# Attention and mixture of experts on one core: the two blocks become one, and the first expert inputs are gathered under another condition

**Profiler page.** The page is one execution under the profiler, slowest core; times in us unless marked ns, Lnnn a source line. Parts: engine busy times, 40 slices in busy tenths (PEclk is TensorE's granted clock), DMA queues, the critical chain, the costliest instruction groups (busy, mean ns, idle before and its releaser), DMA issues.

```text
span 1021.7 us, 25287 instructions
## 1 busy us (share of the span) xinstructions
PE 909.6 (89%) x7110; PEld 697.8 (68%) x7111; DVE 701.2 (69%) x2047; ACT 520.1 (51%) x1052; POOL 402.4 (39%) x358
## 2 busy tenths in 40 slices
PE   1689999999999999999889971299999999999985
PEld 1456667666666676666567641188888888888884
DVE  4656878888888888888777746166666666666653
ACT  2255555555555555555545530155555555555553
POOL 3000121342243124313402335127766766666664
PEclk8799999999999999999989985599999999999998
DMA  6656656555555555556746342624344344344330
GB/s 180 164 159 183 191 158 171 159 172 152 164 168 159 148 164 170 163 145 169 207 141 178 99 136 100 230 43 62 44 57 63 47 56 63 47 59 56 38 40 6
DMA packets 115193, 125.31 MB, mean 123 GB/s; under 512 B 16436, under 2 KB 85812, under 8 KB 114740
## 3 DMA queue, kind: packets, MB, share of 16 engines
q1 hardware_dynamic: 90600, 107.64, 37.5%
q0 software_dynamic: 24544, 17.07, 12.0%
HBM read 77.19 MB, written 51.80 MB: 126 GB/s over the span
## 4 chain that ended last, share of the span: by engine, by line
PE 71%; issue 7%; DMA 7%; DVE 7%; POOL 3%; SPq 2%; ACT 2%; DVEq 1%; POOLq 0%; ACTq 0%
PE ab_ps L1385 18%; PE sc L936 12%; PE y_psb L1406 11%; PE x L946 5%; PE sc L902 5%; PE sc L905 4%; POOL expert_inputs L491 3%; PE x L949 2%; DMA dense<-roles 2%; PE x L1100 2%; PE x L1062 2%; DMA out_dram<-ys,result_now 2%; PE xt_ps L1395 2%; DVE negmax L621 2%; PE x L966 1%
## 5 line engine op out<-in xcount | busy, mean ns | idle before, releaser
L1256 POOL DMA_INDIRECT out_dram<-ys,result_now x142 | 227.2, 1600 | 149.1 <-DMA out_dram<-ys,result_now 57.9
L621 DVE TENSOR_REDUCE negmax<-sc 128x2 f32<-128x512 f32 (+1 forms) x384 | 245.8, 682 | 50.9 <-PE sc L936 47.0
L528 ACT ACTIVATE pk<-sc 128x512 f32<-128x512 f32 x384 | 209.0, 599 | 65.8 <-PE sc L936 60.0
L1385 PE MATMUL ab_ps<-xhl,w_now 128*128 128x512 f32 (+1 forms) x936 | 221.1, 384 | 8.2 <-DVE hT L1333 5.2
L1385 PEld LDWEIGHTS ab_ps<-xhl,w_now 128*128 128x128 f32 x936 | 163.3, 192 | 38.9 <-DVE w_now L1359 7.6
L1333 DVE SCALAR_TENSOR_TENSOR hT<-ab_ps,bias_now,sa 128x512 f32<-128x512 f32 (+1 forms) x156 | 109.3, 701 | 103.8 <-ACT sa L1302 75.3
L1302 ACT ACTIVATE sa<-ab_ps,bias_now 128x512 f32<-128x512 f32 (+1 forms) x156 | 100.8, 646 | 138.8 <-PE ab_ps L1385 135.9
L936 PE MATMUL sc<-km,dense 128*128 128x512 f32 x384 | 145.6, 460 | 24.6 <-DMA dense<-roles 24.6
L466 POOL TENSOR_SCALAR var_eps<-mean_var 128x2 f32<-128x2 f32 x32 | 6.1, 191 | 354.5 <-DVE mean_var L592 354.5
L936 PE MATMUL sc<-qm,dense 128*128 128x512 f32 x384 | 144.1, 456 | 0.0
L1406 PEld LDWEIGHTS y_psb<-w,hT 128*128 128x128 f32 x1136 | 132.7, 192 | 3.9 <-issue 1.3
(11 more groups left out here) (141 smaller groups left out, 1134.5 us busy)
## 6 DMA issues: line engine op xcount, KB each, us to landing
dense<-roles SPq DMA_DIRECT2D x256, 96.0 KB
roles<-hi SPq DMA_DIRECT2D x64, 256.0 KB
km<-roles SPq DMA_DIRECT2D x128, 96.0 KB
qm<-roles SPq DMA_DIRECT2D x128, 96.0 KB
xg<-expert_inputs SPq DMA_DIRECT2D x32, 264.0 KB, 3.0
roles<-lo SPq DMA_DIRECT2D x32, 256.0 KB
out_dram<-xs SPq DMA_DIRECT2D x32, 128.0 KB, 2.9
w<-in_dram SPq DMA_DIRECT2D x16, 256.0 KB
```

The source lines that it names most:

```text
L528: nc.scalar.activation(out.rearrange("p g q -> p (g q)"), bank2(u, b), ACT.Exp).then_inc(exp_ready, 1)
L621: reduce(dst, src, AX.X, ALU.max, negate=True).then_inc(max_ready, 1)
L1256: nc.gpsimd.indirect_dma_start(out_rows, bass.IndirectOffsetOnAxis(result_now[:, o, t:t + 1], 0), ys[:, o, t, :], None, bounds_check=TILES ...
L1385: last_i = nc.tensor.matmul(ab_ps[c % 2][ab][:, 0:n[1] * P], w1_now[:, s, wpart, ab, c * P:(c + 1) * P], xhl[:, s, xpart, 0:n[1] * P], sta ...
```

**Old kernel.**

| what | value |
| --- | --- |
| median of 3 runs | 1025.39 us (1020.77 to 1026.69) |
| profiled execution, its own time | 1023.83 us |
| its span in the trace | 1021.7 us |
| PE busy | 909.6 us (89%) |
| DVE busy | 701.2 us (69%) |
| ACT busy | 520.1 us (51%) |
| POOL busy | 402.4 us (39%) |
| chain that ended last | PE 71%, issue 7%, DMA 7%, DVE 7%, POOL 3%, SPq 2% |

**Reference program.**

```python
# x: [32, 256, 128] float32; 16 heads of 8; E = 8 experts, K = 2, F = 512
x = x + attention(layernorm(x), W_Q, W_K, W_V, W_O)      # causal, with a bias by distance
h = layernorm(x)
xn = h * rsqrt(mean(h * h) + eps) * ln_w
logits = xn @ Wg + bg
vals, idx = top_k(logits, 2)
w = softmax(vals)                                        # two experts for each of 8192 rows
out = sum over e of w[:, e] * (silu(xn @ W1a[e] + b1a[e]) * (xn @ W1b[e] + b1b[e]) @ W2[e] + b2[e])
return x + out
```

**Patch.** Both phases become one block. The buffers that the last scatters read (`pk0`, `pk1`, `xrows`, the slots) and a few tables move out of the scope of the first phase. SyncE issues four of the eight tail fills and ScalarE the other four, on its own queue. ScalarE runs one Silu on a small tile at the end of its first phase. GpSimd counts `rows_sent` up by one ahead of the second-last group of scatters, once all groups before it have landed, and by one more when every scatter, fill and empty row has landed. VectorE computes, for each of the first two slots, which of the two counts it needs: 1 if expert 0 already has more rows than the slot reaches, else 2. The gathers of slots 0 and 1 wait for that count, and slot 2 for the second.

```diff
         tables_chain = sem("tables_chain")
         x1_stored = sem("x1_stored")
         order_known = sem("order_known")
+        rows_sent = sem("rows_sent")
+        counted = sb("counted", [1, 2], fp32)
+        sent_needed = sb("sent_needed", [1, 2], i32)
...
+        blocks = ExitStack()
+        pk0 = sb("pk0", [P, 2, 2, NG, S], fp32)
+        pk1 = sb("pk1", [P, 2, 2, NG, P], fp32)
+        xrows = sb("xrows", [P, RT, 2, ROW], fp32)
+        slot_now = sb("slot_now", [P, 2, RT], u32)
+        tail_row = sb("tail_row", [1, E], i32)
+        expert_f = sb("expert_f", [1, SLOT_TILES + 3], fp32)
+        dropped = sb("dropped", [1, SLOT_TILES + 3], fp32)
+        last_slots = [sb(f"last_slots{i}", [P, 2, RT], u32) for i in range(2)]
+        nought = sb("nought", [P, 1], fp32)
...
+            def fill_tails(eng, queue, first, n):
+
+                tails = nc.values_load_multi_w_load_instructions(tail_row[0:1, first:first + n], [eng.engine], min_val=0,
+                                                                 max_val=E * REGION * CHUNK - CHUNK)[1]
+                for m, e in enumerate(range(first, first + n)):
+                    queue.dma_start(xs_dram[bass.ds(tails[m], CHUNK), :],
+                                    empty_in[e * CHUNK:(e + 1) * CHUNK, :]).then_inc(tails_filled, 16)
...
-            block = part_a.enter_context(nc.Block())
+            block = blocks.enter_context(nc.Block())
...
                 sp.wait_ge(routed, 1)
-                tails = nc.values_load_multi_w_load_instructions(tail_row[0:1, :], [sp.engine], min_val=0,
-                                                                 max_val=E * REGION * CHUNK - CHUNK)[1]
-                for e in range(E):
-                    sp.dma_start(xs_dram[bass.ds(tails[e], CHUNK), :],
-                                 empty_in[e * CHUNK:(e + 1) * CHUNK, :]).then_inc(tails_filled, 16)
+                fill_tails(sp, nc.sync, 0, E // 2)
...
 
                     rows, slots = rows_and_slots(i)
+                    if isinstance(i, int) and i == NB + 1 and h == 0:
+
+                        pool.wait_ge(scattered, 16 * 2 * RT * (NB // 2 - 2))
+                        pool.sem_inc(rows_sent, 1)
                     pool.wait_ge(slots_ready, i - 3)
                     pool.sem_inc(turn_p, 1)
                     for t in range(2 * h, 2 * h + 2):
...
                 schedule(act, iteration)
 
+                nc.scalar.activation(nought[:, :], nought[:, :], ACT.Silu)
+                act.wait_ge(routed, 1)
+                fill_tails(act, nc.scalar, E // 2, E // 2)
...
+                    if isinstance(i, int) and h == 1 and i == NB + 1:
+
+                        ts_(counted[:, :], slot_positions[:, 1:3], float(CHUNK), float(CHUNK), ALU.mult, ALU.add).then_inc(tables_chain, 1)
+                        dve.wait_ge(tables_chain, 1)
+                        ts_(sent_needed[:, :], counted[:, :], next_rows[0:1, 0:1], 1.0, ALU.is_gt, ALU.add)
...
-            block_b = part_b.enter_context(nc.Block())
-
-            @block_b.sync
+
+            @block.sync
...
                 first_tiles = tiles_of(0, 2)
 
-                sp.wait_ge(tails_filled, 16 * E)
-                sp.wait_ge(empty_filled, 16)
-                sp.wait_ge(scattered, 16 * 2 * TILES)
-                load(0, 0, 4, first_tiles[0])
-                load(0, 1, 4, first_tiles[1])
+                needed = nc.values_load_multi_w_load_instructions(sent_needed[0:1, 0:2], [sp.engine], min_val=1, max_val=2)[1]
+                for m in range(2):
+                    sp.wait_ge(rows_sent, needed[m])
+                    sp.sem_inc(turn_s, 1)
+                    load(0, m, 4, first_tiles[m])
                 sp.dma_start(w2[:, :], w2_in).then_inc(w2_loaded, 16)
                 sp.dma_start(b2[:, :], b2_in.rearrange("(a e) d -> a (e d)", a=1)
                              .to_broadcast([P, E * D])).then_inc(w2_loaded, 16)
+
+                sp.wait_ge(rows_sent, 2)
 
                 def step(j):
...
+                pool.wait_ge(scattered, 16 * 2 * TILES)
+                pool.wait_ge(tails_filled, 16 * E)
+                pool.wait_ge(empty_filled, 16)
+                pool.sem_inc(rows_sent, 1)
                 pool.wait_ge(x1_stored, 16 * NB)
                 pool.wait_ge(order_known, 1)
...
                 slot_schedule(pe, iteration)
+            blocks.close()
```

More of the change, by code:

```diff
@@ L137, in build_program @@
             maxT = sba("maxT", [4 * NG, 2, S], fp32r)
-            pk0 = sba("pk0", [P, 2, 2, NG, S], fp32)
-            pk1 = sba("pk1", [P, 2, 2, NG, P], fp32)
             oT = sba("oT", [P, 2, NC, S], fp32)
@@ L154, in build_program @@
             second = sba("second", [1, SLOT_TILES + 3], fp32)
-            dropped = sba("dropped", [1, SLOT_TILES + 3], fp32)
-            expert_f = sba("expert_f", [1, SLOT_TILES + 3], fp32)
             tile_f = sba("tile_f", [1, 2, SLOT_TILES + 3], fp32)
-            tail_row = sba("tail_row", [1, E], i32)
-            last_slots = [sba(f"last_slots{i}", [P, 2, RT], u32) for i in range(2)]
             wg = sba("wg", [P, E], fp32)
@@ L164, in build_program @@
             result_row = sba("result_row", [P, TILES, 2], u32)
-            xrows = sba("xrows", [P, RT, 2, ROW], fp32)
             xfT = sba("xfT", [P, RT * P], fp32)
@@ L177, in build_program @@
             slot = sba("slot", [P, 2, RT], fp32)
-            slot_now = sba("slot_now", [P, 2, RT], u32)
             var_now = sba("var_now", [P, RT], fp32)
@@ L233, in build_program @@
             queries_zero = [sem(f"queries_zero{m}") for m in range(2)]
-            nought = sba("nought", [P, 1], fp32)
             first_loaded = sem("first_loaded")
@@ L839, in _ @@
                 schedule(dve, iteration)
-                links = [0]
+                links = [1]
                 def link(instruction):
@@ L1238, in _ @@
                 sp.wait_ge(x1_stored, 16 * NB)
-            @block_b.gpsimd
+            @block.gpsimd
             def _(pool):
@@ L1280, in _ @@
                     j += 1
-            @block_b.scalar
+            @block.scalar
             def _(act):
@@ L1316, in _ @@
                 slot_schedule(act, iteration)
-            @block_b.vector
+            @block.vector
             def _(dve):
@@ L1370, in _ @@
                 slot_schedule(dve, iteration)
-            @block_b.tensor
+            @block.tensor
             def _(pe):
```

**Outcome.** The kernel needs nearly the same time, 0.28% less.

The changed kernel takes 1023.54 us, the median of 12 runs (1021.63 to 1029.12), against 1026.95 us for the kernel before, median of 12 (1020.77 to 1029.16). The ratio is 0.9972, 95% interval 0.996 to 0.9985: about 2.9 us faster, at least 1.5 and at most 4.1. The profiled execution took 1024.88 us and its span is 1022.8 us; before, it was 1023.83 and 1021.7. So the profiled execution of the changed kernel is slower than the one before, though the median is faster. The traces show where: attention ended later in it.

The account below looks back on a forecast made before the run. TensorE was taken to bound both phases, with the gain in the passage between them: 4.2 us from the earlier gather landing, plus at most some tenths from the Silu table load. Predicted 1020.8 us, range 1016.5 to 1024.8.

Parts of the forecast that it names:

- The passage from attention to the experts decides, and the loops keep their pace.: Between the phases: TensorE bounds both, their loops stay alone; the change acts where TensorE waits for the first expert gather.
- The wait for the fills leaves the chain, and the gather is issued 6.4 us earlier.: First gathers: need only scatters landed long before, so the gather is issued near 645.5, some 6.4 us earlier.
- The fills' bytes still have to move, so only 4.2 us come back.: DMA in the passage: 2.1 MB of fills share engines and queue; gather lands about 650.7, not 654.95, saving 4.2 us.
- The level.: Whole kernel: predicted time 1020.8 us, range 1016.5 to 1024.8.
- The end of the first block, for which ScalarE's first weights waited, is off the path.: ScalarE after the first phase: weights waiting for the block's end at 649.22 come earlier, off the path.
- The Silu table load, moved into ScalarE's idle time, saves some tenths.: ScalarE: the 1.28 us load saves at most some tenths; the chain goes through the second slot's weights at 664.60.
- The two VectorE operations are free.: VectorE: the two small added operations fall into idle time.
- The rival, a slower pace of the expert slots by the moved buffers and the earlier load of `w2`.: Expert slots: 0.2 us in each of 39 would cost 7.8 us, ending at 1029; slower by over 0.5% had chance 0.06.

Follow-up runs that it names:

- the second profile of the changed kernel: The changed kernel run once more, unchanged, on one chip with the kernel before: 1020.87 us, ratio 0.9959 (0.9939 to 0.9979).

**Why the prediction was right in its mechanism and too high in its gain.**

The main cause of the outcome is that the first gather of the experts is no longer issued after the landing of the tail fills, but while they are under way. SyncE issues it 6.7 us earlier, counted from the moment the routing is known (7.1 instead of 13.9 us). It then takes 6.20 us to land where it took 3.04 before, since its first packet starts only as the last fill packets do, 3.3 us after its issue and not 1.1. That is still a gain: before, that packet started 2.0 us after the last fill packet had ended, and now 1.3 us before. TensorE gains 3.6 us at its first transposes and 3.4 us at the end; the medians differ by 3.4 us, and the ratio of 0.9972 says 2.9.

This rests on the rows of the passage. With one block and the moved buffers alone the first transposes came 0.5 us earlier of those 3.6, but the kernel's device time, ratio 0.9979 (0.9958 to 1.0001), isn't told apart from that of the whole change.

Two runs looked into the slow landing. With the gathers issued ahead of SyncE's four fills the first took 5.59 us from issue to landing, so being first in its own queue shortened it by only 0.6 us (0.2 against the second profile of the changed kernel). With no fill on ScalarE's queue either it took 3.5, so in that place four fills on the other queue cost 2.1. The larger gain was one of issue: the first of these runs also took SyncE's four address reads and fill issues from in front of the gather, so that it was issued 4.3 us earlier and landed 5.0 us earlier than in the changed kernel, and the kernel took 1015.98 us, ratio 0.9911.

The Trainium skill, in "DMA: Bandwidth & Descriptors", section "Queues, rings and completion order", says that each DMA engine takes the descriptors of one ring in order and goes round-robin between the rings that have work. The packet records agree: with nothing ahead of it in its own queue the gather's first 512 packets started from 5.3 to 7.5 us after the routing was known, and in that time 16 fill packets of the other queue started too. The first came 2.5 us after the issue, against 1.1 us without those fills, and 2.8 to 3.3 us with fills in both.

Point by point:

- **The passage from attention to the experts decides, and the loops keep their pace.** Right for the experts. From first product to end of span there are 362.8 us before and 363.0 after. The attention part varied by more than the gain: 4.0 us between two executions of the changed kernel.
- **The wait for the fills leaves the chain, and the gather is issued 6.4 us earlier.** Right, 6.7 us. With the gathers waiting for everything again it was issued at 11.7 us instead of 7.1.
- **The fills' bytes still have to move, so only 4.2 us come back.** This is the step that failed, in size and not in kind. The gather was put at 5.2 us from issue to landing (645.5 to 650.7); it took 6.20 in one profile and 5.80 in a second of the same code, so 3.6 and 4.1 us came back at the transposes. The fills' packets began 1.3 us earlier and ended 1.2 us earlier, close to the 1 us of the prediction; it is the gather behind them that was priced too low. The 97% busy DMA engines on which the step leaned were one stretch of 3 us; the next had 84%.
- **The level.** The 1020.8 us that were predicted against the 1023.54 that were measured is 2.7 us. Of these, 1.6 are the starting value: three runs of the kernel before gave 1025.39, twelve gave 1026.95. The other 1.2 are the gain, forecast as 4.6 (4.2 and some tenths for the table load) and measured as 3.4 by the medians. The time lies inside the range of 1016.5 to 1024.8. Against the twelve-run median the forecast was a gain of 6.2 us, over twice the 2.9 that the ratio gives. So the start, taken from three runs, is the larger part of this miss; the late landing of the gather and the table load are the rest.
- **The end of the first block, for which ScalarE's first weights waited, is off the path.** Nearly right. Those weights start 1.8 us after the routing is known once the end is gone (in the kernels in which it issues no fills), against 11.2 before, and with one block alone the first transposes came only 0.5 us earlier.
- **The Silu table load, moved into ScalarE's idle time, saves some tenths.** Most likely wrong, by those tenths; that it saved nothing is read from rows and not from a run. The trace gives the first product 3.56 us earlier and the second slot's first product 3.58 (29.95 against 26.37 us after the routing is known), and Silu lies between them. No run took the preload out by itself. The load lasts 1.28 us in both traces; the Trainium skill, in "ScalarE: Activation LUTs", section "What ACT_TABLE_LOAD costs", has about 1,283 ns for it, which agrees.
- **The two VectorE operations are free.** Right: they end at 620.2, and VectorE still waits for TensorE until 620.51.
- **The rival, a slower pace of the expert slots by the moved buffers and the earlier load of `w2`.** It didn't come: 362.8 and 363.0 us from first product to end.

The parts of the change don't add up. By the profiles each of the larger ones alone, with the one block and the Silu preload, brings well over half: the early gather with all fills on one queue brought the transposes 2.5 us forward, the fills on two queues with the old condition 2.3, both together 3.6 (4.1 in the second profile). Each takes the same wait for the fills from another side. The device times, ratios 0.9954 and 0.9958 against 0.9972 and 0.9959 for the whole change, don't tell the three apart.

That the profiled execution of the changed kernel had the longer span comes from attention, whose order of work the change leaves alone but for one wait on GpSimd and two small operations on VectorE. In seven profiles of kernels with the moved buffers it ended between 637.9 and 642.5 us, and the changed kernel itself gave 642.5 once and 638.5 once. A single pair of spans would have hidden a gain of 3 us. A part of this goes with the granted clock: its mean from 498 to 543 us was 0.89 in the execution that gave 642.5 and 0.96 in the one that gave 638.5, and over eight profiles the four with 0.89 ended at 638.9 to 642.5 and the other four at 637.9 to 638.5. Why the clock was lower in some, and why those four still differ by 3.6 us, stays open.

**What to carry to other kernels.**

A transfer that the next phase waits for is issued ahead of bulk that nobody waits for: here an urgent gather that no longer waited for the fills to land, with the fills on two queues, bought 3.6 us at the transposes, and issuing it in front of four bulk fills another 4.5 to 5.0. A second queue starts bulk work earlier, but its packets then run beside the urgent ones (2.1 us here, once the gather went first). What is pushed back can turn into the next wait (4.5 us at the third slot when all fills went last). Where parts of a program vary by more than the change is worth, measure from a common event next to the change, not from the start.

**What the runs showed of the hardware.**

- The same 264 KB gather took 2.9 to 3.1 us from issue to landing with the fills landed or all but over, 3.5 with only scatters about, 5.6 beside four fills on another queue, and 5.8 to 6.2 behind four and beside four more.
- Two queues hardly moved the fills' 2.1 MB faster. By the packet records the fills took 8.5, 8.4 and 8.1 us on one queue (the kernel before, all fills on SyncE, and one block alone) and 8.6, 8.1 and 7.4 us on two. The Trainium skill, in "DMA: Bandwidth & Descriptors", section "Issuing engines are not separate DMA queues", says that issuing from several engines saves only the time of issue; the 1.3 us by which the first packet came earlier are spent ahead of the transfer too, as each engine reads four addresses and not eight.
- GpSimd's last scatter landed 6.52 us after its issue beside fills on two queues, and with the gathers waiting for everything it was the last link of the chain.
- The end of attention, after some 638 us, moved by 4.0 us between two executions of the same kernel and by up to 4.7 over all eight profiles. The mean granted clock from 498 to 543 us was 0.96, 0.92 or 0.89 in them, and the four latest ends all had 0.89.
